# Four fused graph layers on eight cores: joined 512-column weight products, layer-0 scores out of the W2 product, parametric rectifier on ScalarE

## What was changed

W1 and W0 lie side by side in memory, as do Wagg and Wself, so a pair has one product `w10` and one `wL1`, each 12 matmuls of 512 columns, with one PSUM bank for each graph. W2 gets two more columns, u = Wv @ aw, so that the product `w2` has 258 columns and gives both scores; ScalarE adds the constant as it copies them out. The slopes become ScalarE's Prelu: in place of the Identity for `z0`, and as an operation of its own for `lth`. The bias product is two matmuls of 256 columns rather than one of 512. `watt` has one bank for each graph and signals each. Host-side layouts of inputs give 2 KB runs for `x` and weights, small inputs are one transfer, warm-up matmuls are placed anew, VectorE splits the first three weight blocks, the last store is issued by ScalarE, and all timetables and bank numbers are new.

```diff
+WARM_UPS = {('score', 0): 10, ('turn0', 0): 3, ('w2', 0): 7, ('s0row', 0): 1}
...
             load_x(0)
-            sp.dma_start(wv_t_sb[:, :, :], wv_t.rearrange("(c p) d -> p c d", p=P)).then_inc(done["score_in"], 16)
-            sp.dma_start(aw_sb[:, :, :], aw).then_inc(done["score_in"], 16)
-            load_w(W2, wk[2])
+            sp.dma_start(small_sb[:, :], small).then_inc(done["small_in"], 16)
+            sp.dma_start(wv_t_sb[:, :, :], wv_t).then_inc(done["wv_in"], 16)
+            load_w(W2)
             load_x(1)
+            load_w(W10)
+            load_w(W10 + 1)
             load_adj(0)
-            load_w(W1, wk[1])
...
+            def s0c(p):
+
+                wait(act, "score_const", 1)
+                wait(act, "hw2_ps", p + 1)
+                act.activation(s0[:, p, :, :], of_both("w2", p, feat, feat + 2), ACT.Identity,
+                               bias=score_const[:, 0:1]).then_inc(done["s0"], 1)
...
-                    last = act.activation(z0[:, p % RING, b, :], square("s0row", p)[:, b, :], ACT.Identity,
-                                          bias=s0_bias[:, p, b:b + 1])
+                    last = act.activation(z0[:, p % RING, b, :], square("s0row", p)[:, b, :], ACT.Prelu,
+                                          bias=s0[:, p, b, 1:2], alpha=SLOPE)
...
+            def lth_(p):
+                wait(act, "th", p + 1)
+                wait(act, "e4", p - RING + 1)
+                act.activation(lth[:, p % RING, :, :], th[:, p % RING, :, :], ACT.Prelu, alpha=SLOPE4)\
+                    .then_inc(done["lth"], 1)
...
+            wait(act, "y", n_graphs)
+            act.dma_start(out_d[pairs - 1, :, G - 1, :], xs[:, pairs - 1, G - 1, :]).then_inc(y_stored, 16)
...
-            def score0(p):
-                wait(dve, "score_rows", 1)
-                wait(dve, "s0", p)
-                wait(dve, "h0", p + 1)
-                for b in range(G):
-                    for j, row in enumerate((uj_row, ui_row)):
-                        last = dve.tensor_tensor_reduce(unused0[:, b, j, :], h_of[0][:, p % RING, b, :], row, 1.0, 0.0,
-                                                        ALU.mult, ALU.add, s0[:, p, b, j:j + 1])
-                last.then_inc(done["s0"], 1)
...
-            def lz0_(p):
...
-            def lth_(p):
...
+            def weigh(dst, b, hi, lo, right_hi, right_lo, first=True, closes=True):
+
+                for c in range(chunks):
+                    for i, (left, right) in enumerate(((hi, right_hi), (hi, right_lo), (lo, right_hi))):
+                        last = pe.matmul(dst, left[:, c, b, :], right(c), start=(first and c == 0 and i == 0),
+                                         stop=(closes and c == chunks - 1 and i == 2), skip_group_check=True)
                 return last
...
+                for b in range(G):
+                    last = weigh(of_graph("w2", p, b, 0, feat + 2), b, h0t_hi[:, p % RING], h0t_lo[:, p % RING],
+                                 lambda c: w2u_hi[:, c, :], lambda c: w2u_lo[:, c, :])
+                last.then_inc(done["hw2_ps"], 1)
+
+            def w10(p):
+
+                bank_free("w10", p, ("x1", p + 1))
...
+                for b in range(G):
+                    weigh(of_graph("w10", p, b, 0, 2 * feat), b, h0t_hi[:, p % RING], h0t_lo[:, p % RING],
+                          lambda c: wts_hi[:, W10 + c, :], lambda c: wts_lo[:, W10 + c, :], closes=False)
+                    last = pe.matmul(of_graph("w10", p, b, feat, 2 * feat), ones_r[:, :], bias_l0[:, :], start=False,
+                                     stop=False, skip_group_check=True)
+                last.then_inc(done["hw10_ps"], 1)
...
+            def wL1(p):
...
+                for b in range(G):
+                    last = weigh(of_graph("wL1", p, b, 0, 2 * feat), b, h2t_hi[:, p % RING], h2t_lo[:, p % RING],
+                                 lambda c: wts_hi[:, WL1 + c, :], lambda c: wts_lo[:, WL1 + c, :], closes=False)
+                last.then_inc(done["hw_l1_ps"], 1)
```

More of the change, by code:

```diff
@@ L21 @@
 SCALE = 8.0
[L23 to L33 removed]
[4 rows of a table removed]
[L38 to L50, removed]
+SLOPE = 0.2
@@ new lines @@
+SLOPE4 = 0.1
+BLOCKS = 7
+W2, W10, WL1, WGCN, WATT = 0, 1, 3, 5, 6
+DVE_SPLITS = 3
+PE_ORDER = {
+    "score": [0],
+    "sconst": [1],
[4 rows of a table added]
+    "trT": [9, 16, 23, 26, 47, 48, 65, 85],
+    "tin": [13, 20, 30, 31, 52, 53, 67, 89],
+    "tout": [17, 22, 34, 36, 54, 58, 74, 92],
+    "amT": [29, 43, 44, 50, 62, 68, 88, 99],
[4 rows of a table added]
+    "wgcn": [66, 70, 93, 94, 102, 108, 114, 115],
+    "late": [69],
+    "s4row": [81, 84, 105, 107, 116, 117, 123, 125],
+    "agg4": [98, 101, 110, 112, 120, 121, 126, 128],
+    "watt": [109, 118, 119, 122, 124, 127, 129, 130],
@@ new lines @@
+    "uhi": [2],
+    "h0hi": [3, 9, 15, 20, 36, 42, 58, 77],
+    "bhi": [7],
[4 rows of a table added]
+    "trt": [16, 27, 39, 41, 66, 68, 83, 108],
+    "inner": [23, 32, 45, 48, 70, 71, 86, 113],
+    "amt": [43, 63, 64, 69, 85, 88, 118, 122],
+    "h2": [47, 56, 60, 65, 84, 92, 102, 121],
+    "h2hi": [55, 57, 74, 75, 90, 94, 107, 123],
+    "hwagg": [61, 62, 87, 91, 100, 101, 119, 128],
+    "h3": [78, 79, 111, 112, 116, 117, 136, 138],
+    "a3hi": [81, 82, 114, 115, 120, 129, 139, 141],
+    "later": [89],
+    "h4": [98, 99, 126, 127, 140, 142, 151, 152],
@@ L87 @@
[L87 to L90, removed]
[12 rows of a table removed]
-    "gpre": [151, 165, 178, 202, 231, 244, 255, 266],
[6 rows of a table removed]
-    "lth": [180, 195, 215, 234, 257, 270, 279, 284],
[4 rows of a table removed]
[4 rows of a table added]
+    "wlo_d": [4, 12, 13],
+    "h0lo": [8, 18, 29, 36, 63, 66, 98, 116],
+    "ulo": [9],
+    "consts": [11],
+    "blo": [15],
+    "deg": [16, 19, 32, 35, 41, 47, 71, 83],
+    "att": [20, 38, 43, 44, 82, 88, 117, 146],
@@ L132 @@
+    "trans": [3, 7, 8, 9, 30, 32, 51, 68],
+    "wlo": [4, 21, 22, 83],
[3 rows of a table added]
+    "self": [19, 34, 43, 44, 66, 67, 81, 93],
+    "dh": [26, 40, 46, 47, 49, 62, 65, 84],
+    "resc": [31, 50, 54, 55, 59, 64, 96, 103],
+    "rstd3": [35, 36, 69, 70, 77, 78, 89, 99],
+    "gt": [37, 38, 52, 53, 75, 80, 90, 94],
+    "gscale": [39, 42, 71, 72, 79, 82, 95, 100],
[3 rows of a table added]
 }
 BANK = {
[L135 to L138, removed]
[4 rows of a table removed]
-    "trT": [2, 1, 3, 6, 2, 6, 2, 6],
@@ L144 @@
[L144 to L152, removed]
-}
+    "score": [0],
+    "sconst": [1],
+    "late": [5],
[3 rows of a table added]
+    "trT": [6, 6, 0, 1, 2, 7, 2, 6],
+    "w10": [(2, 3), (4, 5), (2, 3), (6, 7), (3, 4), (5, 6), (3, 4), (3, 4)],
@@ L156, in in_order @@
+    "amT": [1, 7, 2, 0, 6, 2, 5, 7],
[3 rows of a table added]
+    "wgcn": [7, 7, 7, 6, 7, 7, 0, 2],
+    "s4row": [4, 5, 6, 5, 7, 3, 6, 6],
+    "agg4": [5, 3, 7, 1, 0, 7, 2, 0],
+    "watt": [(2, 3), (4, 5), (2, 3), (4, 5), (0, 1), (6, 7), (1, 2), (3, 4)],
+}
+WARM_UPS = {('score', 0): 10, ('turn0', 0): 3, ('w2', 0): 7, ('s0row', 0): 1}
+WARM_BANK = 4
 def in_order(timetable):
@@ L159, in in_order, with graph_layers @@
                                                for p, at in enumerate(places))]
-def graph_layers(nc, x, adj, wv_t, bv, aw, ab, wk, bk, w_cat_t, w_gcn, b_gcn, w_att, w_att_t, a_att, out):
-    n_graphs, nodes, feat = x.shape
-    pairs = n_graphs // G
+def graph_layers(nc, x, adj, w, wv_t, w_att_t, small, bk, b_gcn, out):
+    pairs, feat = x.shape[1], x.shape[3]
+    n_graphs = pairs * G
     chunks = feat // P
     width = G * feat
[L167 to L171, removed]
+    n_bk = bk.shape[0] // 2
+    assert x.shape[0] == P and width == 512 and len(PE_ORDER["turn0"]) == pairs
     out_d = out.rearrange("(q b) n d -> q n b d", b=G)
@@ L184, in graph_layers @@
         minus_half = sb("minus_half", [P, G])
-        wts = sb("wts", [P, 7, chunks, feat])
-        wts_hi = sb("wts_hi", [P, 7, chunks, feat], F32R)
-        wts_lo = sb("wts_lo", [P, 7, chunks, feat], F32R)
+        wts = sb("wts", [P, BLOCKS, width])
+        wts_hi = sb("wts_hi", [P, BLOCKS, width], F32R)
+        wts_lo = sb("wts_lo", [P, BLOCKS, width], F32R)
+        w2u_hi = sb("w2u_hi", [P, chunks, feat + 2], F32R)
+        w2u_lo = sb("w2u_lo", [P, chunks, feat + 2], F32R)
         wv_t_sb = sb("wv_t_sb", [P, chunks, feat])
         w_att_t_sb = sb("w_att_t_sb", [P, chunks, feat])
-        aw_sb = sb("aw_sb", [P, chunks, 2])
+        small_sb = sb("small_sb", [P, 9])
+        aw_sb = small_sb[:, 0:4].rearrange("p (c j) -> p c j", c=chunks)
+        bv_sb, a_att_sb = small_sb[:, 4:6], small_sb[:, 6:8]
         aw_sum = sb("aw_sum", [P, chunks])
[L192 to L198, removed]
+        wa_row = sb("wa_row", [P, feat])
+        gcn_bias_row = sb("gcn_bias_row", [P, feat])
+        score_const = sb("score_const", [P, 1])
         bias_f32 = sb("bias_f32", [2 * n_bk, feat])
@@ L223, in graph_layers @@
         h_of = {s: sb(f"h_of{s}", [P, RING, G, feat]) for s in LAYERS}
```

(214 more changed lines are left out.)

232 lines of the change are left out of this document (98 added, 134 removed), and 103 rows, old and new, of tables (ACT_ORDER, BANK, DVE_ORDER, PE_ORDER).

## The program it belongs to

```python
h = relu(layernorm(x));  Xw = h @ Wv + bv                       # layer 0
e = leaky_relu(sj[:, None, :] + si[:, :, None] + ab, 0.2)       # sj, si = Xw @ aw, two halves
T = adj * exp(e) / row sums
x = x + relu(h @ W0 + b0 + T@h @ W1 + b1 + T@T@h @ W2 + b2)
h = relu(layernorm(x));  x = x + relu(concat(h, adj@h / deg) @ W.T)            # layer 1
h = relu(layernorm(x));  x = x + relu(An @ h @ Wgcn + bias)                    # layer 2
h = relu(layernorm(x));  s = (h @ w) @ a                                       # layer 3
A = 8 * tanh((s_i + s_j) / 8);  A = where(A >= 0, A, 0.1 * A)
A = exp(A) * adj, rows scaled;  x = x + A @ h @ w
```

## Baseline

| what | before |
|---|---|
| median time | 163.43 us |
| span of the profiled execution, slowest core | 161.8 us |
| spans of the eight cores | 158.9 to 161.8 us |
| TensorE matmul busy | 147.6 us (91%), 1072 instructions |
| VectorE busy | 127.8 us (79%), 507 instructions |
| ScalarE busy | 88.5 us (55%) |
| GpSimd busy | 73.5 us (45%) |
| chain that ended last | PE 37%, DVE 27%, issue 8% |

### Its profile

How to read it: one execution, slowest core, us unless ns; L and a number is a source line. 1 busy time by engine, 2 the same in 40 slices (tenths; PEclk the granted TensorE clock), 3 DMA queues, 4 the chain that set the end, 5 groups by cost and what they waited for, 6 DMA issues and landing times.

```text
span 161.8 us, 3443 instructions; the slowest of 8 cores (158.9 to 161.8 us)
## 1 busy us (share of the span) xinstructions
PE 147.6 (91%) x1072; PEld 137.3 (85%) x1072; DVE 127.8 (79%) x507; ACT 88.5 (55%) x196; POOL 73.5 (45%) x129
## 2 busy tenths in 40 slices
PE   7648999999999999999999999999999999869960
PEld 7437988989878899999999999989999899758850
DVE  0349999899695956394556898998999999999980
ACT  3156356668756196642885063947848547465400
POOL 2249926914646501929620346157077573322200
PEclk9995799999999999999999999999999999999995
DMA  3698891000000000000000000000000002002334
GB/s 133 162 273 254 239 292 50 0 0 6 0 4 0 0 4 0 0 0 4 0 0 4 2 0 0 6 0 0 0 2 4 0 0 67 2 0 67 130 100 164
DMA packets 9711, 7.96 MB, mean 49 GB/s; under 512 B 1112, under 2 KB 9694, under 8 KB 9694
## 3 DMA queue, kind: packets, MB, share of 16 engines
q1 hardware_dynamic: 9694, 7.75, 16.3%
HBM read 5.65 MB, written 2.10 MB: 48 GB/s over the span
## 4 chain that ended last, share of the span: by engine, by line
PE 37%; DVE 27%; issue 8%; ACT 2%; POOL 1%; DVEq 0%; ACTq 0%
PE banks L783 23%; PE banks L801 7%; DVE stats L571 5%; DVE xs L639 4%; PE banks L808 3%; DVE unused L603 3%; DVE agg_lo L663 3%; DVE gcn_sum L673 2%; DVE unused_row L699 2%; PE banks L796 2%; DVE unused L683 2%; PE banks L791 2%; DVE moments L577 1%; DVE lth L690 1%; DVE h2t_lo L657 1%
## 5 line engine op out<-in xcount | busy, mean ns | idle before, releaser
L374 POOL TENSOR_TENSOR rstd<-var_eps,minus_half 128x2 f32<-128x2 f32 x32 | 23.6, 741 | 34.0 <-DVE var_eps L582 33.9
L449 ACT ACTIVATE h_of<-xs,shift,rstd 128x256 f32<-128x256 f32 x48 | 26.3, 598 | 14.4 <-DVE shift L587 14.4
L783 PE MATMUL banks<-wts_hi,h0t_hi 128*128 128x256 f32 x96 | 29.8, 311 | 0.0
L571 DVE BATCH_NORM_STATS2 stats<-xs 128x6 f32<-128x256 f32 x64 | 23.8, 412 | 6.6 <-DMA xs<-in_x 6.4
L783 PE MATMUL banks<-wts_hi,h0t_lo 128*128 128x256 f32 x96 | 27.5, 286 | 0.0
L783 PE MATMUL banks<-wts_lo,h0t_hi 128*128 128x256 f32 x96 | 27.5, 286 | 0.0
L783 PEld LDWEIGHTS banks<-wts_hi,h0t_hi 128*128 128x128 f32 x96 | 18.6, 194 | 2.1 <-issue 1.9
L783 PE MATMUL banks<-wts_hi,h2t_hi 128*128 128x256 f32 x64 | 19.2, 300 | 0.0
L783 PE MATMUL banks<-wts_hi,agg_hi 128*128 128x256 f32 x64 | 18.8, 294 | 0.3 <-issue 0.2
L783 PEld LDWEIGHTS banks<-wts_lo,h0t_hi 128*128 128x128 f32 x96 | 18.7, 194 | 0.1
L783 PEld LDWEIGHTS banks<-wts_hi,h0t_lo 128*128 128x128 f32 x96 | 18.6, 194 | 0.0
(11 more groups left out here) (98 smaller groups left out, 382.3 us busy)
## 6 DMA issues: line engine op xcount, KB each, us to landing
xs<-in_x SPq DMA_DIRECT2D x8, 256.0 KB, 7.6
out<-xs SPq DMA_DIRECT2D x16, 128.0 KB, 1.8
adj_sb<-in_adj SPq DMA_DIRECT2D x8, 128.0 KB, 6.9
wts<-in_wk SPq DMA_DIRECT2D x3, 256.0 KB, 6.1
wts<-in_w_cat_t SPq DMA_DIRECT2D x2, 256.0 KB, 7.3
wv_t_sb<-in_wv_t SPq DMA_DIRECT2D x1, 256.0 KB, 3.3
wts<-in_w_gcn SPq DMA_DIRECT2D x1, 256.0 KB, 7.1
wts<-in_w_att SPq DMA_DIRECT2D x1, 256.0 KB, 5.1
```

Source lines behind the costliest of these rows:

```text
L374: pool.tensor_tensor(rstd[:, s, p, :], var_eps[:, s, p, :], minus_half[:, :], ALU.pow)\
L449: last = act.activation(h_of[s][:, p % RING, b, :], xs[:, p, b, :], ACT.Relu, bias=shift[:, s, p, b:b + 1], scale=scale[:, p, b:b + 1])
L571: last = dve.bn_stats(stats[:, s, p, b, :], xs[:, p, b, :])
L783: last = pe.matmul(dst[:, b, :], left[:, c, b, :], right[:, w, c, :], start=(first and b == 0 and c == 0 and i == 0), stop=(closes and c = ...
```

## A guess before measuring

TensorE was taken to bound the kernel from about 20 to 130 us; join 1.3, VectorE 4, head 4 and tail 0.5 us sum to some 10 us, so 153.5 us, range 148 to 160 us.

## Measured

The kernel now needs 1.5% less time.

The changed kernel takes 160.6 us (160.46 to 160.78, four runs) against 163.16 us of the kernel before (four executions; the 163.43 us above is the median of its first three): a ratio of 0.9847, with a 95% interval of 0.9825 to 0.987. It is faster, by 1.5% where I forecast 6%. (One execution of the kernel before took 178 us, 9% more than its others, and is left out of the ratio as a slow run.)

What follows compares the result with a forecast made beforehand.

Steps and rivals of the forecast that it cites:

- within 2%: Outcome for the whole kernel: time within 2% of the kernel before, chance 0.09; faster by over 2% had 0.84, slower 0.07.
- the bias product: Steady part: the bias matmul, 0.42 us once for each pair, becomes two matmuls, which gains nothing.
- the case against me: Joined products: if 0.42 us is the price of 512 columns, 37 us lost, about 190 us; chance of slower 0.07.
- The join: Steady part: joining 24 pairs of matmuls in each of 8 pairs of graphs saves 192 x 0.007 us, about 1.3 us.
- The case on the other side: Joined products: 512 columns at 0.42 us cost 0.19 us more than two short matmuls, about 190 us; slower: 0.07.
- VectorE's relief: VectorE loses about 23 of 127.8 us, mostly beside a full TensorE; 4 us back behind 100 us, where VectorE ends the chain.
- first step: From about 20 to 130 us TensorE bounds the kernel, busy for all 20 us between 70 and 90 us.
- The head and the tail: Head: longer transfers, fewer waits and placed warm-ups give about 4 us; tail: the split signal gives perhaps 0.5 us.

## Afterwards

### Why the prediction was right or wrong

The direction was right and the size wrong: forecast 153.5 us (148 to 160), measured 160.6 us, so 7.1 us of the forecast gain didn't come. A gain of 1.5% lies in the case "within 2%", to which I gave a chance of 0.09.

**The main cause of the small gain is the bias product, which the forecast set down as neutral.** I wrote that the bias, 0.42 us once for each pair, "becomes two matmuls, which gains nothing". It lost. A 6-row matmul between 128-row ones costs far more than its columns: 0.32 us to the next start, and 0.10 and 0.11 us on its two neighbours, 0.52 us against 0.12 us for the same 256 columns with 128 rows. The change made 16 such places of 8. With zero rows added so that the matmul has 128 rows, and nothing else changed, the kernel takes 154.8 instead of 160.6 us; with the two 6-row matmuls of a pair side by side, which leaves 8 places as before, 157.8 us. So doubling the places cost some 3 us. The same padding gives the kernel before only 1.3 us, from 163.65 to 162.36: more than half of the price that it paid already was hidden behind other waits, and in the changed kernel it is felt nearly in full. With padded rows in both kernels the change is worth 6.5 us, with 6 rows in both 2.5 us (by the ratios of the times), so the 6 rows took some 4 us of its gain. The row was before me: 0.42 us stood beside 0.114 us for 256 columns, and I used it only as the price of 512 columns in the case against me.

In the trace the weight load of a 6-row matmul starts only with the matmul itself, and so does the next 128-row load, where between 128-row matmuls a load starts 0.23 us ahead. Padded, the load is ahead again. Why a load doesn't go ahead at a change of row count is not shown.

Of the Trainium skill, the page "TensorEngine Tiling (Array Packing)", section "Key Properties", says that changing the tiling mode drains TensorE; the delays on both sides of the 6-row matmul agree with that, but no run here shows that a mode is what changes. The page "TensorE: Matmul & The Clock Gate", section "Why this matters for your kernels", has a single matmul of 32 rows take the same time as one of 128. No run here has a matmul by itself; inside this stream one of 6 rows differs, 0.52 against 0.12 us, and for such a stream the measurement decides.

**The join** of two 256-column matmuls into one of 512 was forecast at 1.3 us, from 0.007 us of fixed cost for each of 192 matmuls saved. A 512-column matmul takes 0.232 us and two of 256 take 0.236 (0.118 each from start to start, where the forecast had 0.114), so the rows give 0.004 us each, 0.8 us together; with each joined matmul issued as two again the kernel takes 1.0 us more. That the columns set most of the rate was right, and the size nearly so. The fixed cost was not what I took it for: over 0.107 us for each 256 columns, a short matmul has 0.011 us and a long one 0.018 us, so most of that time goes with the columns too. The case on the other side, 0.42 us for 512 columns, is refuted by the same rows: the price belonged to the 6 rows.

**VectorE's relief** was forecast at 4 us, behind 100 us, and the term was too large. VectorE lost 20 us of work; with 16 us of that load put back, outside the chain of dependences, the kernel takes 162.5 instead of 160.6 us, so the load is worth about 1.9 us, some 0.8 us of it in the head and the rest in the last layers. That most of it would lie beside a full TensorE was right.

The forecast's first step, that TensorE bounds the kernel before from about 20 to 130 us, held only in part: there, 3.1 us taken off TensorE by padding the bias moved the end by 1.3 us, in the changed kernel some 6 us taken off the same way moved it by 5.8 us. The change as a whole turned TensorE's stream into what sets the end, which is why the bias cost was felt nearly in full. Which part of it did that wasn't isolated.

**The head and the tail** were forecast at 4 and 0.5 us. The first weight product starts 3.5 us earlier in the median core (16.0 to 12.5), though only 1.5 us in the slowest one, which had 6.8 us of half clock; from the last matmul's start to the end it takes 3.4 instead of 4.7 us. These come from the two traces and were not undone by a run. The price of the 6 rows (4 us), VectorE (2.1 us less than forecast), the join and the head less what the tail gave more come to some 6 of the 7.1 us; the rest stays open.

### What to carry to other kernels

Price a matmul by the distance between starts, its neighbours' included, before you move it or make two of it: here a 6-row matmul in a stream of 128-row ones cost four times its columns. Rows of zeros can be cheaper than few rows. A busy share alone doesn't say that an engine's own stream sets the time: busy for 19.6 of 20 us, TensorE passed on 1.3 of 3.1 us taken off it; with no idle time from 20 to 110 us, 5.8 of some 6 us. So take a known piece off its stream and see what reaches the end, and after relieving the other engines look for what the stream spends beside the main work.

### What the runs showed of the hardware that was not expected

A float32r matmul of 6 rows and 256 columns among 128-row ones took 0.32 us to the next start and delayed both neighbours by 0.1 us; two side by side took 0.43 us together; with 128 rows it took 0.12 us and delayed nothing. The weight load of the 6-row matmul, and of the 128-row one behind it, started at most 0.01 us ahead of its matmul, where loads between 128-row matmuls of 512 columns start 0.23 us ahead. ScalarE's Prelu took 421 ns for 128x256 and 366 ns for 128x128, within 2 ns of Exp (420 ns) and Tanh (364 ns) for the same shapes, and the run held a single table load.
